# Counting a cycle's edges with one matmul over summed one-hots instead of sixteen

**Trace summary.** One profiled execution on the slowest core, in us unless ns is written; L12 is line 12 of the kernel. 1 busy time (PEld: TensorE's weight loads), 2 busy tenths in 40 slices (PEclk: granted clock), 3 DMA queues, 4 the chain that ended last, 5 costly groups with the idle time before them and its releaser, 6 DMA issues.

```text
span 712.3 us, 11244 instructions
## 1 busy us (share of the span) xinstructions
PE 480.4 (67%) x2195; PEld 333.2 (47%) x2195; DVE 389.1 (55%) x801; ACT 194.8 (27%) x517; POOL 459.3 (64%) x572
## 2 busy tenths in 40 slices
PE   6665666666666666676666667666665489999943
PEld 5543333434333333343333334343332489999643
DVE  4445454445455454545454544545454656777796
ACT  1211122212121122212111212222111245666445
POOL 2377777777777777777777777777777223333643
PEclk9755555555555555555555555555555589999978
DMA  6333333433333333333333333333333355878103
GB/s 178 106 104 102 104 114 108 120 110 117 111 104 103 110 105 119 118 110 110 114 108 99 116 105 118 111 117 113 105 108 91 104 179 140 243 224 233 39 0 92
DMA packets 64846, 83.92 MB, mean 118 GB/s; under 512 B 19539, under 2 KB 43524, under 8 KB 64829
## 3 DMA queue, kind: packets, MB, share of 16 engines
q1 hardware_dynamic: 39885, 39.07, 18.7%
q0 software_dynamic: 13312, 27.29, 14.5%
q10 hardware_dynamic: 11632, 17.39, 6.8%
HBM read 63.61 MB, written 20.08 MB: 117 GB/s over the span
## 4 chain that ended last, share of the span: by engine, by line
POOL 40%; DMA 19%; PE 17%; issue 15%; DVE 7%; ACT 1%; DVEq 0%; ACTq 0%; SPq 0%; POOLq 0%
POOL res L600 29%; POOL work L600 11%; DMA work<-ytab,srci 9%; DMA spill<-work 8%; PE psH L764 7%; PE psC L764 6%; DVE work L1041 2%; PE psH L696 2%; DMA hotb<-hot_dram 1%; DVE res L1173 1%; PE psT L821 1%; DMA res<-in_x 1%; DVE res L1242 1%; PE psC L680 0%; DVE res L1175 0%
## 5 line engine op out<-in xcount | busy, mean ns | idle before, releaser
L600 POOL DMA_INDIRECT res<-ytab,srci x312 | 297.8, 955 | 116.4 <-issue 95.1
L716 PE MATMUL psH<-w1e,work 128*128 128x256 f32 x416 | 215.5, 674 | 92.3 <-ACT work L847 92.3
L716 PEld LDWEIGHTS psH<-w1e,work 128*128 128x128 f32 x416 | 121.9, 323 | 152.4 <-ACT work L847 133.7
L1041 DVE TENSOR_TENSOR res<-psH,res 128x512 f32 (+1 forms) x78 | 53.9, 691 | 144.7 <-DMA res<-ytab,srci 141.6
L861 ACT ACTIVATE work<-res 128x512 f32 (+1 forms) x78 | 49.1, 630 | 295.7 <-DVE res L1041 164.5
L600 POOL DMA_INDIRECT work<-ytab,srci x104 | 99.1, 953 | 31.7 <-issue 31.7
L710 PE MATMUL psT<-ident,work 128*128 128x128 f32 x208 | 69.0, 435 | 39.5 <-issue 37.5
L1055 DVE TENSOR_TENSOR psX<-work,psX 128x512 f32<-128x512 f32 x104 | 72.2, 694 | 28.3 <-ACT work L861 28.3
L1142 DVE TENSOR_TENSOR work<-res,psX 128x512 f32<-128x512 f32 x103 | 70.6, 688 | 28.7 <-PE psC L764 15.4
L710 PEld LDWEIGHTS psT<-ident,work 128*128 128x128 f32 x208 | 30.0, 203 | 100.6 <-issue 98.6
L618 POOL TENSOR_TENSOR agg<-agg,srci 128x64 f32 x104 | 32.2, 309 | 68.4 <-ACT srci L908 68.1
(11 more groups left out here) (146 smaller groups left out, 380.6 us busy)
## 6 DMA issues: line engine op xcount, KB each, us to landing
work<-in_edge_attr SPq DMA_DIRECT2D x103, 128.0 KB, 2.1
hot_dram<-hotb ACTq DMA_DIRECT2D x26, 256.0 KB, 2.0
spill<-work ACTq DMA_DIRECT2D x26, 256.0 KB, 2.3
res<-spill SPq DMA_DIRECT2D x25, 256.0 KB, 3.0
res<-ytab,srci POOLq DMA_INDIRECT x312, 2.6
hotb<-hot_dram SPq DMA_DIRECT2D x13, 256.0 KB, 2.6
work<-hot_dram SPq DMA_DIRECT2D x13, 256.0 KB, 2.8
h2x_dram<-agg ACTq DMA_DIRECT2D x25, 125.0 KB, 2.3
```

The source lines that it names most:

```text
L600: pool.indirect_dma_start(rows[:, j * F:(j + 1) * F], None, ytab, bass.IndirectOffsetOnAxis(ap=srci[:, j, g:g + 1], axis=0)).then_inc(gath ...
L716: pe.matmul(psH[q % 2][:, b * 2 * F:(b + 1) * 2 * F], eat[:, q % 2, b * P:(b + 1) * P], w1e[:, :, :].rearrange("p a f -> p (a f)"), start= ...
L1041: dve.tensor_tensor(slot(i, q), psH[q % 2][:, :], slot(i, q), ALU.add).then_inc(h_ready, 1)
```

**Old kernel.**

| | before |
|---|---|
| median of 3 runs | 711.49 us |
| the profiled execution, own time | 714.07 us |
| its span | 712.3 us |
| TensorE matmul busy | 480.4 us (67%) |
| GpSimd busy | 459.3 us (64%) |
| VectorE busy | 389.1 us (55%) |
| ScalarE busy | 194.8 us (27%) |
| count matmuls, L728, x416 | 26.9 us busy |
| one-hots, L1020, x104 | 43.1 us busy |
| gathers, L600, x416 | 396.9 us busy |
| chain that ended last, by engine | GpSimd 40%, DMA 19%, TensorE 17%, issue 15%, VectorE 7% |
| mean granted TensorE clock, 100 to 500 us | 0.50 |
| the same, 600 to 680 us | 1.00 |

**Computes.**

```python
def _bn(h, gamma, beta):
    mu = jnp.mean(h, axis=0, keepdims=True)
    var = jnp.mean((h - mu) ** 2, axis=0, keepdims=True)
    return (h - mu) * jax.lax.rsqrt(var + EPS) * gamma + beta
row, col = src, dst
h = jnp.concatenate([x[row], edge_attr], axis=1)
h = relu(_bn(h @ W1 + b1, g1, be1))
s = segment_sum(h, col, num_segments=n)
cnt = segment_sum(jnp.ones((h.shape[0], 1)), col, num_segments=n)
agg = jnp.where(cnt > 0, s / jnp.maximum(cnt, 1.0), 0.0)
h2 = jnp.concatenate([x, agg], axis=1)
h2 = relu(_bn(h2 @ W2 + b2, g2, be2))
out = _layernorm(x + relu(h2 @ Wl + bl))
```

**Change tried.** VectorE gets one more operation a group, a reduction that adds the four tiles' one-hots into 64 bf16 columns of `hots` (a free stretch of `agg`). TensorE multiplies the 256 columns of four groups with the ones in one matmul. Three drains that carried TensorE's signals are gone; the last matmul before each of them carries the signal. The wait for `cnt_ps` moves from the first one-hot of a cycle to its first reduction.

```diff
+        hots = agg[:, GF:GF + U * WIN // 2].bitcast(BF16)
...
                 for b in range(2):
-                    pe.transpose(psT[q % 2][:, b * P:(b + 1) * P], ear[:, q % 2, b * P:(b + 1) * P], ident[:, :])
-                pe.drain().then_inc(ea_turned, 1)
+                    last = pe.transpose(psT[q % 2][:, b * P:(b + 1) * P], ear[:, q % 2, b * P:(b + 1) * P], ident[:, :])
+                last.then_inc(ea_turned, 1)
...
                 for b in range(2):
-                    pe.matmul(psH[q % 2][:, b * 2 * F:(b + 1) * 2 * F], eat[:, q % 2, b * P:(b + 1) * P],
+                    last = pe.matmul(psH[q % 2][:, b * 2 * F:(b + 1) * 2 * F], eat[:, q % 2, b * P:(b + 1) * P],
                                      w1e[:, :, :].rearrange("p a f -> p (a f)"), start=True, stop=True)
-                pe.drain().then_inc(prod_ready, 1)
+                last.then_inc(prod_ready, 1)
...
-                pe.wait_ge(hotb_ready, U * (i + 1))
+                pe.wait_ge(hots_ready, U * (i + 1))
...
-                for q in range(U):
-                    for j in range(TILES):
-                        pe.matmul(psC[0][:, q * WIN:(q + 1) * WIN], onesb[:, :], hotb[:, q, j * WIN:(j + 1) * WIN],
-                                  start=(j == 0), stop=(j == TILES - 1))
+                last = pe.matmul(psC[0][:, 0:U * WIN], onesb[:, :], hots, start=True, stop=True)
                 for h in range(H2 if turned_out else 0):
-                    pe.matmul(psC[0][:, U * WIN + h * PN:U * WIN + (h + 1) * PN], w2x[:, h * P:(h + 1) * P],
+                    last = pe.matmul(psC[0][:, U * WIN + h * PN:U * WIN + (h + 1) * PN], w2x[:, h * P:(h + 1) * P],
                               xt0[:, bass.ds(i * PN, PN)], start=True, stop=True)
-                pe.drain().then_inc(cnt_ps, 1)
+                last.then_inc(cnt_ps, 1)
...
             def onehot_b(i, q):
                 g = U * i + q
                 if q == 0 and not (isinstance(i, int) and i == 0):
-                    dve.wait_ge(cnt_ps, i)
                     dve.wait_ge(hot_saved, 16 * i)
...
+            def sum_tiles(i, q):
+
+                dve.wait_ge(hotb_ready, U * i + q + 1)
+                if q == 0 and not (isinstance(i, int) and i == 0):
+                    dve.wait_ge(cnt_ps, i)
+                with nc.allow_low_precision(reason="sums of four zeros and ones are exact"):
+                    dve.tensor_reduce(hots[:, q * WIN:(q + 1) * WIN],
+                                      hotb[:, q, :].rearrange("p (j w) -> p w j", j=TILES), AX_X, ALU.add
+                                      ).then_inc(hots_ready, 1)
...
                     sum_h(i, q)
+                    if q < U - 1:
+                        sum_tiles(i, q + 1)
+                    elif not (isinstance(i, int) and i == NI - 1):
+                        sum_tiles(i + 1, 0)
                     if q == 1 and not (isinstance(i, int) and i == 0):
                         add_counts(i - 1)
...
             dve.memset(psX[:, :], 0.0)
+            sum_tiles(0, 0)
             edge_step(0)
```

More of the change, by code:

```diff
@@ L185, in gnn_kernel @@
         h2x = agg[:, H2 * P:H2 * P + H2 * PN]
+        hots = agg[:, GF:GF + U * WIN // 2].bitcast(BF16)
+        assert H2 * P + H2 * PN <= GF
         assert NT == NI - 1 and all((i + 1) * KEEP * GF <= NI * KEEP * GF - N + i * PN for i in range(NT))
@@ L231, in gnn_kernel @@
         hotb_ready = sem("hotb_ready")
+        hots_ready = sem("hots_of_four_tiles")
         cnt_ps = sem("cnt_psum_ready")
```

**After the run.** Change in run time: +0.82%.

The changed kernel took 715.08 us in the median of 18 runs (711.88 to 720.64), the kernel before, timed beside it, 709.28 us (707.63 to 713.97, 18 runs). The ratio is 1.0082, with a 95% interval of 1.0057 to 1.0107: 5.8 us slower. Timed a second time on another occasion, the ratio was 1.0115 (1.0080 to 1.0150). The middle of the prediction, 711.9 us, was 3.2 us low.

What follows compares the result with a forecast made beforehand. GpSimd's 416 gathers, about 522 us, were taken to set the edge stage's pace. The time before, 711.5 us, plus 0.5 us at the last cycle's first gather gave 712; 711.9 us was predicted, range 708 to 716.

Steps and rivals of the forecast that it cites:

- no change beyond 1%: Whole kernel: time stays within 1% of the kernel before, chance 0.87; faster by over 1% 0.06, slower 0.07.
- the late h: VectorE, edge stage: one h a cycle comes about 0.45 us late, is caught up next group, and gathers don't feel it.
- the stretch before the first gather: Start of the kernel, ahead of the edge stage's gathers: the prediction gave no term for any change here.
- The strongest way to a slower time: Edge stage: VectorE's extra accesses lengthen GpSimd's gathers, 20 ns on each of 416, 8 us, 720 us; no own chance given.
- TensorE's matmuls: Edge stage: TensorE loses 15 of 16 count matmuls a cycle and three kinds of drain, off the path, giving back nothing.
- The first gather of the last cycle: Hand-over to last cycle, waiting for counts: about 1.6 us come in, about 1.1 us go out, 0.5 us later.
- The reduction was taken at 0.45 us: VectorE, each group: reading 256 elements costs 0.45 us with its wait, judged from the one-hot's 0.41 us.

**Why the prediction was right in its bound and wrong in its size and its reason.**

**The outcome.** 711.9 us and no change beyond 1% were forecast; measured were 715.08 us and a ratio of 1.0082 (1.0057 to 1.0107). The time lies inside the range of 708 to 716, but the loss is 5.8 us, not 0.5. That it held is in part luck: timed a second time beside the kernel before, the changed kernel took 717.87 us, over the range, at a ratio of 1.0115 (1.0080 to 1.0150).

**The main cause.** GpSimd's gathers set the pace of the edge stage, and the change makes some of them longer. VectorE's one-hot reads both its inputs, the row 0 to 63 and the window positions, from SBUF. A gather that begins while such a one-hot runs (over 0.1 us before its end) ends 0.83 us after the one-hot does, so it takes up to 1.19 us instead of 0.953. Before, 7 of 416 gathers began so; in two traces of the changed kernel 45 and 49, and the stretch from the first gather's start to the last one's grew from 522.85 us to 525.72 and 528.02. The number that shows it: with the constant row in PSUM, and everything else as changed, 42 gathers began under a one-hot, took 0.951 us in the mean, that stretch was 522.37 us, and the ratio fell from 1.0082 and 1.0115 to 1.0033 (1.0008 to 1.0059). That is 3.5 to 5.8 us by the ratios (0.49% and 0.82% of 710) and 3.4 to 5.7 us by the traces.

By the Trainium skill, "SBUF — State Buffer", section "Who interferes with whom", a VectorE instruction with two SBUF inputs contends with a GpSimd instruction that reads SBUF, and whichever comes first holds the shared port. The traces agree where the two meet at the gather's start: the 0.83 us count from the one-hot's end, and with one SBUF input the lengthening is gone. Where the page has either instruction hold the port to its end, the traces differ: a one-hot that begins 0.06 us or more into a gather takes its 0.41 us beside it, and the gather its 0.95.

**The second part.** The first gather waits for the last rows of the table, and it started at 29.63 and 29.67 us in the two traces of the changed kernel instead of 27.06. A DMA that loads 16 KB of the program's instructions occupied 26.77 to 28.14 us in the first of them, and the table store's last 7 rows moved only at its end, from 28.13 us on. The five traces with a late first gather all show such rows and the five others none. In the first trace this part is 2.57 us of the 5.16 by which the window sums began later, in the second 2.61 of 7.42; the stretch with the longer gathers grew by 2.87 and 5.17 us. It isn't needed for the loss: with the drains put back, or with the sixteen matmuls put back, the first gather started at 27.11 and 26.82 us and the ratios were 1.0100 and 1.0148. No run moved the load alone, so its price in the median isn't shown.

**What the change did to lengthen the gathers.** The one-hots were there before and cost next to nothing, since nearly all of them ended ahead of a gather's start or shortly behind it, or began after it. The reduction (0.58 us) delays h of the group that follows the counts' addition, and the one-hot with it, onto a gather's start: with the reduction alone, 28 gathers began under a one-hot, and the stretch from first to last gather took 523.90 us. The second place of the cycle belongs to the cycle's first group, whose h waits for its gather's landing. That h began 2.97 us after the start of the group's fourth gather instead of 2.81 with the whole change, 2.67 with the drains put back, and 3.42 with the drains alone taken out, where the one-hot fell behind the gather's start and did no harm (523.08 us). In all of these it began 0.15 us after the landing, so it is the landing that moved (2.82, 2.67, 2.51 and 3.25 us after the gather's start). So the drains move that place, though not all of how was traced; the loads of edge attributes, released by TensorE's signals, are issued at other points of the cycle in these kernels, which fits but was not tested. Neither half alone costs a measurable amount (1.0017 and 1.0014, both intervals hold 1).

**The step that failed.** The prediction said that the late h "is caught up in the next group; gathers run up to four groups ahead and do not feel it". h was indeed caught up, with 1.53 us of wait to spare. But gathers did feel it, through no semaphore: what moved was an operation that shares a resource with them. The step looked only at waits. The forecast also left the stretch before the first gather untouched, at nothing, and it grew by 2.57 us. The strongest way to a slower time had the place right, VectorE lengthening gathers on the path, but took the added accesses for the cause and 20 ns on each of 416, 8 us, for the size; the cause was an old operation moved by the new one, and the sum of all gathers grew by 2.4 and 4.7 us in the two traces, 6 and 11 ns a gather.

**Terms that held.** TensorE's matmuls fell from 480.4 to 421.1 us of busy time and gave back nothing: without the drains alone the ratio was 1.0017 (0.9991 to 1.0043). The first gather of the last cycle, which waits for the counts, waited 1.18 us instead of 0.58; 0.5 us had been forecast. The reduction was taken at 0.45 us with its wait from a one-hot of the same 256 elements and measured 0.58.

**What stays open.** With the constant row in PSUM 0.33% or 2.3 us are left. In the trace they don't lie between the first and the last gather: that stretch, with the longer wait for the counts in it, was 0.48 us shorter than before. The first gather started at 28.64 us in that trace, 1.58 us later than before, again with the table's last rows behind the load of instructions, and that is the likely rest. Why the load comes at that moment in some kernels and not in others was not tested; the order in which semaphores are numbered was ruled out (ratio 1.0111). With the drains or the sixteen matmuls put back, the traced executions reach the window sums 3.0 and 5.1 us later than before, while the ratios, over 5 and 4 runs, stand for 7.1 and 10.5 us; what the other executions lost is not seen. The two profiled spans (712.3 and 712.2 us) hide the loss, since the profiled execution of before lost 4.6 us in the window sums, with TensorE at a granted clock of 0.50 from 584 to 590 us, behind a wait of 7.39 us.

**What to carry to other kernels.**

An operation off the critical path can still lengthen the one that sets the pace, if the two share a port. Before adding work to the engine with slack, list which of its operations have both inputs in SBUF and where they stand against GpSimd's starts, since the new work moves them all. Moving one input to an idle PSUM bank took that tie away at no cost in the operation's own time (0.41 us either way). A median duration won't show such a loss (0.953 and 0.952 us here); the sum of unrounded durations, the maximum and the start-to-start distance do. And where a stage starts later than before with the same work ahead of it, read the DMA packets of what it waits for: here a load of instructions was in the way.

**What the runs showed of the hardware.**

- The hold works the other way round too, and the two meet in a narrow place. Over all traces with the row in SBUF, a one-hot that had begun 0.036 to 0.1 us ahead of a gather stretched the gather (1.14 to 1.21 us) and kept its own time. One that began between 0.034 us ahead and 0.03 us behind the gather's start was stretched itself (0.43 to 0.49 us instead of 0.42), with the gather at its 0.95. One that began 0.06 us or more into a gather ran beside it with no effect on either (0.41 to 0.42 and 0.95 us). So the gather needs what the two share only near its start. With the row in PSUM neither was stretched (0.41 and 0.95 us).
- A 16 KB load of the program's instructions took 0.96 to 1.55 us as one DMA packet, and in five of ten traces the last rows of a store moved only when it had ended, so that what waited for the store started 1.8 to 2.2 us later.
- TensorE's mean granted clock between 100 and 500 us was 0.50 before and with the drains put back, and 0.55 in the changed kernel, where TensorE was busy for 214.8 us of that stretch instead of 258.3. It gave nothing back there, since TensorE is off the path.
- The reduction of 256 bf16 elements to 64, read 64 elements apart, took 0.58 us in the stage, while that of 512 f32 elements from PSUM to 128 took 0.69 us.
- Execution times of the same kernel spread by 0.9%: 707.63 to 713.97 us before. The two profiled executions differ by 4.6 us in the window sums alone, with the clock behind one wait at 0.50 in one and at 1.00 in the other.
